# Moving norms, token transposes and weight remainders to other steps of a two-layer mixture-of-experts kernel

### What does this kernel compute?

```python
x = x + ffn1(_layernorm(x), token_ids, ctx)      # x: 4x256x256, so 1024 tokens of 256
x = x + ffn2(_layernorm(x), Wg, W1, W2, W3)
# ffn1: 4 experts of 256 hidden units, the token's id chooses the expert
g = silu(einsum('bsd,fd->bsf', h, Wg[e])); u = einsum('bsd,fd->bsf', h, Wu[e])
y = einsum('bsf,df->bsd', g * u, Wd[e])          # Wg, Wu and Wd are all ctx
# ffn2: 8 experts of 176 hidden units, softmax over the two best scores
scores = einsum('btd,ed->bte', x, Wg); topk_s, topk_i = top_k(scores, 2)
h = silu(einsum('btd,hd->bth', x, W1[e])) * einsum('btd,hd->bth', x, W2[e])
y = y + w[..., e:e + 1] * einsum('bth,dh->btd', h, W3[e])
```

### Which lines change?

Some stages are put into other steps. For the second half's first norm, normalisation goes from step 1 to 5, transposes from 4 to 7, high parts of the tokens from 4 to 7 and remainders from 5 to 7. For the first half's second norm, the power and the normalisation come one step earlier, the remainders too, and the high parts ahead of the rounding of the activation. For the second half's second norm the power comes one step earlier on GpSimd. Weight pieces 5, 6 and 7 are split one step earlier, and piece 3 of feed-forward 2 two steps later. The wait ahead of the scores is split, so that the first two products wait for less.

```diff
 STAGES = {
...
-    "inverse_deviation": (1, 4, 5),
-    "normalise": (1, 4, 4),
-    "transpose_tokens": ((4, 0), (6, 0), (6, 1)),
-    "tokens_hi": (4, 5, 6),
-    "tokens_lo": (5, 5, 5),
+    "inverse_deviation": (1, 3, 4),
+    "normalise": (5, 3, 4),
+    "transpose_tokens": ((7, 0), (6, 0), (6, 1)),
+    "tokens_hi": (7, 5, 6),
+    "tokens_lo": (7, 4, 5),
...
-SPLIT_AT = {c - 3: (0, c) for c in range(FIRST_PIECES, CHUNKS[0])}
-SPLIT_AT |= {6 + 2 * c: (1, c) for c in range(4)}
-SPLIT_AT |= {FIRST[1, 0] + c - 5: (1, c) for c in range(4, CHUNKS[1])}
+SPLIT_AT = {1: ((0, 4), (0, 5)), 2: ((0, 6),), 3: ((0, 7),)}
+SPLIT_AT |= {q: ((1, c),) for c, q in enumerate((6, 8, 10, 14))}
+SPLIT_AT |= {FIRST[1, 0] + c - 5: ((1, c),) for c in range(4, CHUNKS[1])}
...
                 nc.scalar.activation(silu[:, q % BUFFERS, :], z_banks(q)[0][:], ACT.Silu).then_inc(silu_done, 1)
+                first_tokens = (1, 0) in due("tokens_hi", q)
+                if first_tokens:
+                    tokens_hi(1, 0)
                 if q >= 1:
                     round_act(q - 1)
...
-                for way in due("tokens_hi", q):
-                    tokens_hi(*way)
+                if not first_tokens:
+                    for way in due("tokens_hi", q):
+                        tokens_hi(*way)
...
-                pe.wait_ge(hT_lo_done, KD * ln_no(1, h) + KD)
+                pe.wait_ge(hT_hi_done, KD * ln_no(1, h) + KD)
                 pe.wait_ge(router_lo_done, 1)
+
+                pe.wait_ge(hT_lo_done, KD * ln_no(1, h) + 1)
                 for k in range(KD):
                     nc.tensor.matmul(y[h][0][0:2 * EXPERTS2, :], router_hl[:, k, :, :].rearrange("p a e -> p (a e)"),
                                      hT_hi[:, h, k, :], start=(k == 0), stop=False, skip_group_check=True)
+                pe.wait_ge(hT_lo_done, KD * ln_no(1, h) + KD)
                 for k in range(KD):
```

More of the change, by code:

```diff
@@ L318, in _ @@
                     inverse_deviation(*way)
-                if q in SPLIT_AT and SPLIT_AT[q] not in VECTOR_LO:
-                    weight_lo(*SPLIT_AT[q])
+                for piece in SPLIT_AT.get(q, ()):
+                    if piece not in VECTOR_LO:
+                        weight_lo(*piece)
         @block.scalar
@@ L398, in _ @@
                     gates_out(*way)
-                if q in SPLIT_AT:
-                    weight_hi(*SPLIT_AT[q])
+                for piece in SPLIT_AT.get(q, ()):
+                    weight_hi(*piece)
             round_act(NSTEPS - 1)
@@ L538, in _ @@
                 nc.vector.tensor_tensor(act[:, i, :], gated[:, i, :], factor, ALU.mult).then_inc(act_done, 1)
-                if q in SPLIT_AT and SPLIT_AT[q] in VECTOR_LO:
-                    weight_lo(*SPLIT_AT[q])
+                for piece in SPLIT_AT.get(q, ()):
+                    if piece in VECTOR_LO:
+                        weight_lo(*piece)
                 if q == ROUTER_STEP:
```

### What did one profiled run look like?

How to read it: one execution, slowest core, us unless ns; L and a number is a source line. 1 busy time by engine, 2 the same in 40 slices (tenths; PEclk the granted TensorE clock), 3 DMA queues, 4 the chain that set the end, 5 groups by cost and what they waited for, 6 DMA issues and landing times.

```text
span 163.4 us, 2425 instructions
## 1 busy us (share of the span) xinstructions
PE 152.9 (94%) x892; PEld 130.3 (80%) x892; DVE 115.1 (70%) x225; ACT 65.4 (40%) x115; POOL 55.9 (34%) x47
## 2 busy tenths in 40 slices
PE   7679799999995999999999999999999999999991
PEld 2268689898982788888889678888888888888890
DVE  0898999955989985799999765937444744444452
ACT  3386557644741633474324522214222222222210
POOL 0599925789796320955474000000000000000000
PEclk9999999999999999999999999999999999999999
DMA  3967325232133000230000000000000300000003
GB/s 115 327 212 234 96 70 138 84 96 49 56 96 93 4 0 4 83 110 0 0 0 4 2 0 2 4 0 0 0 0 0 126 6 0 0 0 4 0 2 128
DMA packets 4332, 8.76 MB, mean 54 GB/s; under 512 B 736, under 2 KB 864, under 8 KB 4320
## 3 DMA queue, kind: packets, MB, share of 16 engines
q1 hardware_dynamic: 4176, 8.60, 17.0%
q10 hardware_dynamic: 144, 0.00, 0.0%
HBM read 7.55 MB, written 1.05 MB: 53 GB/s over the span
## 4 chain that ended last, share of the span: by engine, by line
PE 48%; DVE 20%; issue 14%; POOL 10%; ACT 3%; DMA 2%; DVEq 0%; POOLq 0%; ACTq 0%
PE z L626 28%; PE y L651 17%; POOL gated L315 8%; DVE act L538 5%; DVE act_lo L503 4%; DVE norm L436 3%; DVE stats L421 2%; DMA x_sb<-x_dram 2%; DVE x_sb L449 2%; DVE gated L528 2%; ACT act_hi L352 2%; POOL rstd L285 1%; DVE w_lo L509 1%; PE y L585 1%; DVE mv L424 1%
## 5 line engine op out<-in xcount | busy, mean ns | idle before, releaser
L626 PE MATMUL z<-hT_hi,w_hi 128*128 128x512 f32 x120 | 47.6, 397 | 1.0 <-DVE w_lo L509 0.8
L626 PE MATMUL z<-hT_hi,w_lo 128*128 128x512 f32 x120 | 47.2, 393 | 0.0
L651 PE MATMUL y<-w_hi,act_lo 128*128 128x256 f32 x152 | 43.2, 284 | 0.0
L651 PE MATMUL y<-w_hi,act_hi 128*128 128x256 f32 x152 | 43.0, 283 | 0.0
L651 PE MATMUL y<-w_lo,act_hi 128*128 128x256 f32 x152 | 43.0, 283 | 0.0
L503 DVE TENSOR_TENSOR act_lo<-act,act_hi 128x512 fp32r<-128x512 f32 x38 | 33.1, 870 | 13.8 <-ACT act_hi L352 13.2
L380 ACT ACTIVATE silu<-z 128x512 f32<-128x512 f32 x38 | 22.7, 598 | 43.8 <-PE z L626 43.8
L626 PE MATMUL z<-hT_lo,w_hi 128*128 128x512 f32 x120 | 37.1, 391 | 0.0
L275 POOL TENSOR_TENSOR w_lo<-raw,w_hi 128x768 fp32r<-128x768 f32 (+1 forms) x15 | 27.3, 1830 | 19.3 <-ACT w_hi L327 19.3
L352 ACT CAST act_hi<-act 128x512 fp32r<-128x512 f32 x38 | 23.5, 618 | 25.9 <-DVE act L538 25.6
L651 PEld LDWEIGHTS y<-w_hi,act_lo 128*128 128x128 f32 x152 | 29.0, 191 | 1.8 <-DVE act_lo L503 0.2
(11 more groups left out here) (48 smaller groups left out, 76.1 us busy)
## 6 DMA issues: line engine op xcount, KB each, us to landing
raw<-weights_dram SPq DMA_DIRECT2D x11, 384.0 KB, 3.2
raw<-weights_dram SPq DMA_DIRECT2D x8, 256.0 KB, 4.7
x_sb<-x_dram SPq DMA_DIRECT2D x4, 256.0 KB, 4.6
out_dram<-x_sb SPq DMA_DIRECT2D x4, 256.0 KB, 2.5
consts_sb<-consts_dram SPq DMA_DIRECT2D x1, 68.0 KB, 3.9
ids_sb<-token_ids_dram ACTq DMA_DIRECT2D x1, 4.0 KB, 3.9
router_raw<-router_dram SPq DMA_DIRECT2D x1, 8.0 KB, 3.2
```

Of the source, the lines that this page charges most:

```text
L626: return nc.tensor.matmul(bank[:], w[b][:, c, cols], tokens[:, h, k, :], **flags)
L651: last = nc.tensor.matmul(o, a[:, q % BUFFERS, rows], w[b][:, c, wd], start=(first and j == 0), stop=(c == CHUNKS[b] - 1 and j == 2), skip ...
```

### How fast was the old version?

| What | Value |
|---|---|
| Time, median of 3 runs | 166.74 us (165.06 to 167.89) |
| Profiled execution | 165.18 us, span 163.4 us |
| TensorE, VectorE, ScalarE, GpSimd busy | 152.9, 115.1, 65.4, 55.9 us |
| 6 up matmuls of a step of feed-forward 1 (in the chain) | 1.39 us |
| 12 down matmuls of a step (in the chain) | 1.43 us |
| 12 up matmuls of a step of feed-forward 2 (in the chain) | 2.75 us |
| Rounding of one activation, ScalarE, mean | 618 ns |
| One normalisation of 128 tokens, VectorE, mean | 705 ns |
| The chain's two first normalisations together | 0.73 us |
| Gate product of feed-forward 1, GpSimd, mean | 1452 ns |

### What was predicted before the run?

The prediction took TensorE to bound nearly everything. It summed -2.2 us (second place), -0.4 us (copies and split wait) and +1.5 us (first place) to -1.1 us, so 165.6 us, range 162.8 to 168.8.

### Faster or slower?

Run time went up by 1.8%.

The changed kernel takes 169.64 us (median of 10 runs, 168.11 to 170.13) against 167.01 us (10 runs) for the kernel before: ratio 1.0178, 95% interval 1.0125 to 1.0231. It is slower, clear of the noise; the interval leaves open whether by more than 2%. The profiled execution took 169.05 us.

A forecast was written before the change was run, and what follows sets the result against it.

The forecast's parts named there:

- the first place: Second half's first norm, normalised from 16.54 us: its 2.0 us loss goes, 3.5 us comes elsewhere, a loss of 1.5 us.
- 1.3 and 2.2 us of new waits: Around the second half's moved transposes: 1.3 us of transposes waiting, about 2.2 us of the next up products waiting.
- up products would wait 2.2 us for rounding, copies and remainders: Up products after the moved transposes wait for a rounding, high copies (1.07 us), products between and remainders (1.28 us).
- The expected 1.3 us of transposes waiting for the normalisation: Second half's transposes, now directly before the step that uses them, were expected to wait 1.3 us.
- leaving the old place: Second half's normalisation leaves its place at 16.54 us, and TensorE's 2.0 us loss there goes.
- VectorE had too little room there: VectorE was 9.56 of 10 us busy from 24 to 34 us, where the second half's normalisation now falls.
- the second place: First half's second norm, from 49.13 us: normalising one step earlier, at about 47.2 us, gains 2.2 of 3.0 us lost.
- copies taken early and the split wait: Earlier token copies and the split wait ahead of the scores give some 0.4 us more.
- The strongest way to slower: GpSimd's gate products stretch the moved normalisation to 4 us, TensorE stops 6 us, the second place gains nothing: 170.3 us.

The follow-up runs named there:

- the first four experiments: Changed kernel with remainders earlier (165.85 us), zero matmuls added (168.69 us), second half's first norm put back (166.15 us); kernel before with that norm moved alone (169.01 to 172.98 us).

### Why was the prediction wrong?

It forecast 165.6 us, 1.1 us faster; the kernel took 169.64 us against 167.01 us. The main cause is one order on VectorE: with normalisation, transposes and token parts of the second half moved directly ahead of their use, the remainders of the tokens stand behind the activation product of step 7, which hangs on a gate product that GpSimd starts behind a weight remainder. TensorE stops in the up products of step 8 and then runs at half clock, 4.1 us in all in the trace. Putting only the remainders ahead of that activation product brought the time to 165.85 us (1.0006 of the kernel before), and splitting that one weight piece a step later, so that its remainder falls behind the gate product, brought it to 166.84 us (1.0046).

In what follows the lag is how much later TensorE starts the same products than in the kernel before, each read in one traced execution. For the first place the prediction added up 2.0 us saved, 1.3 and 2.2 us of new waits and nothing for the clock, a loss of 1.5 us. The traces give 0.4 us saved, 3.0 us of new waits and 1.5 us for the clock, a loss of 4.1 us; the lag at the down products of step 6 is 4.2 us.

- **That up products would wait 2.2 us for rounding, copies and remainders.** This is the step whose path failed. The sum ran through ScalarE's copies and left out that the remainders stand behind an activation product in VectorE's own list. ScalarE began its copies at 30.62 us and took 1.06 us; the remainders began at 33.58 us. The up products took 3.91 us by their starts instead of 1.38, 2.5 us more, and the down ahead of them was followed 0.5 us late, with a wait for the copies. The expected 1.3 us of transposes waiting for the normalisation did not come: it took 1.80 us and was over in time. So the two waits together, 3.0 us against 3.5, came out near by luck.
- **No term for the clock.** After the stop the clock was 0.50 from 36 to 38 us, TensorE's lower level of 1.2 GHz where 2.4 GHz is full, and the next down and up took 0.73 and 0.81 us longer by their starts. With TensorE given matmuls of zeros during the stop, both were back at 1.4 us and the clock stayed at 1.00. The Trainium skill, "TensorE: Matmul & The Clock Gate", Part 1, says that a gate sets the clock to full or half rate by how busy the engine has recently been; the trace agrees, with 0.50 after the idle stretch and 1.00 where it was filled.
- **That leaving the old place would save 2.0 us.** Mis-sized: 0.4 us. TensorE was 1.4 us early at the up products of step 5, but 1.0 us of that was the transposes' own work, which it did in step 7 instead. Before, the transposes had kept it from 19.11 to 21.26 us, and only 1.1 us of this was idle; and a weight remainder on VectorE now made TensorE wait 0.5 us for a rounded activation's remainder there.
- **That VectorE had too little room there.** The prediction leaned on its 9.56 of 10 us busy. With one stage taken ahead of another and the same work, the loss vanished; the load was not the limit.
- **That the second place would gain 2.2 us.** Right: TensorE's lag fell by 2.3 us between the up products of step 14 and the down products of step 11, and transposes no longer wait for rows. That was all the idle time there, which the prediction had put at 3.0 us. The normalisation itself hardly became shorter (3.25 us against 3.50, with gate products on GpSimd beside it); less the lag of 4.1 us it began at 47.0 us, as forecast, and this earlier start made the gain.
- **That copies taken early and the split wait would give 0.4 us.** Wrong sign: 1.9 us were lost at the scores and gates that follow. Piece 3's weight remainder (59.38 us, 1.83 us) now stands ahead of the gate product of step 15, and the choice of experts stands behind that step's activation product on VectorE; TensorE waits 0.8 us for gate rows and 0.7 us for score rows there. With piece 3 back in its old step, and the tokens' remainders early, the 0.8 us went, but the normalisation beside it grew from 3.24 to 4.74 us and nothing was won (167.05 us, 1.0041 of the kernel before). So the piece costs about the same in both places, to within what these runs resolve. What makes the wait for score rows was not isolated.
- **The strongest way to slower** came near in time (170.3 us) by naming the stop of TensorE, but by luck, since its two grounds were not the ones: the normalisation was not drawn out there, and the second place did gain.

With the second half's moves and the split of pieces 5 to 7 undone the kernel took 166.15 us (0.9979 of the kernel before), so the other moves cancel each other to within what these runs resolve. With these moves alone made, the two lowest of four executions took 169.01 and 170.19 us.

The two profiled spans differ by 3.9 us, the medians by only 2.6. This goes with the clock on record. The traced execution of the kernel before had full clock throughout; its other executions often did not. In 18 of the 19 beside the first four experiments it took 165.09 to 165.39 us at a mean granted clock of 1.00, 166.03 to 166.84 us at 0.99 and 167.13 to 167.74 us at 0.98. The changed kernel took 168.11 us in its one execution at 1.00, 168.53 to 169.05 us at 0.99, where the traced one lies, and 169.60 to 170.13 us at 0.98. So in the execution at 1.00 the half clock after the stop was missing or shorter; where the clock fell in the executions without a trace is not known.

### What carries over to other kernels?

Where each engine works its list in order, price a moved stage by the whole list ahead of it on its engine, followed across engines, not by its own inputs: the remainders could have been made at about 31.3 us and were made at 33.6, for a product that waited on a third engine. Here the stage that feeds TensorE belonged ahead of one whose result TensorE needs three steps later. When a stage moves away from a wait, count as saved only the idle time, not the work that comes back elsewhere: 1.0 of the 1.4 us came back. When TensorE does stop, add the half clock that can follow to the price of the stop; here it was 1.5 us on a 2.5 us stop.

### What did the runs show of the hardware that was not expected?

- The half clock comes after TensorE has begun to work again: idle around 33 us, still 1.00 in the window 32 to 34 us, 0.50 from 36 to 38 us. Reading the clock only in the idle stretch would have missed it.
- The clock also fell near the start in five of the eight profiled executions (0.61, then 0.50 from 8 to 11 us in the kernel with zero matmuls). There TensorE had waited 1.9 to 2.7 us for gate rows, in the three others 1.4 to 1.9 us, so this wait alone does not settle it: at 1.9 us the clock fell with the second half's norm put back and stayed at 1.00 in the changed kernel. In the kernel with zero matmuls the fall put the first down 0.67 us later than in the changed kernel.
- One normalisation of 128 tokens takes about 400 ns at the median. Beside a gate product on GpSimd it took 830 to 1381 ns in the changed kernel, and 1922 ns (50.2 to 52.1 us) beside a weight remainder (50.08 us, 1.88 us long) in the kernel with weight piece 3 split in step 12 again; a set of four took 1.80 us in a quiet place and 4.74 us in a busy one. The Trainium skill, "GPSIMD Engine Reference", Specifications, says that GpSimd shares its paths to SBUF with VectorE and contends with some kinds of VectorE instruction; the traces agree in direction, with these numbers.
